# First part of an attention kernel: two tiles to a round, K K, transposes, V V

### Which function is being tuned?

```python
x = L0_attn_x                                  # (4, 4096, 1024) f32
xn = (x - mean) / sqrt(var + 1e-5)             # layernorm over the last axis
qkv = einsum('bsd,de->bse', xn, qkv_weights)   # weights (1024, 3072), 16 heads of 64
q, k, v = pre_q, pre_k, pre_v                  # k: (S, H, Dh) transposed, then reshaped to (-1, S, Dh)
a = softmax(causal(q @ k^T / 8)); s = a @ v
x_q = clip(round(xn / x_scale), -128, 127)     # x_scale = max(amax(|xn|), 1e-6) / 127 per row
g = silu((x_q @ weight_q.T) * x_scale * weight_scale + bias)
return x + s * g
```

### What was edited?

The loop of `first_part` takes two tiles a turn. K of both tiles comes first, with the scatter of the previous turn's second tile after them; then the transposes of the next two tiles, the scatter of the first K, V of the two tiles that lie four back, the statistics of two tiles, and the strewn entries of both indices. The statistics of tile 3 stand ahead of the loop. Operations, tiles and semaphores are as before.

```diff
--- before.py
+++ after.py
@@ -68,28 +68,38 @@
                  NT - 2: ("pm", NT - 3)}
         self.early = set(early.values())
         for e in (("load", 0), ("load", 1), ("wk",), ("load", 2), ("load", 3), ("stats", 0),
-                  ("stats", 1), ("cast",), ("norm", 0), ("norm", 1), ("wv",), ("stats", 2), ("tr", 0)):
+                  ("stats", 1), ("cast",), ("norm", 0), ("norm", 1), ("wv",), ("stats", 2), ("tr", 0), ("stats", 3)):
             add(e)
-        for i in range(NT):
+
+        for i in range(0, NT, 2):
             if i == 6:
                 add(("wq",))
             if i == 10:
                 add(("cst",))
-            if i + 1 < NT:
-                add(("tr", i + 1))
+            if i == 0:
+                add(("tr", 1))
             add(("kk", i))
-            if i + 2 < NT:
-                add(("norm", i + 2))
-            if i >= VLAG:
-                add(("vv", i - VLAG))
-            if i + 4 < NT:
-                add(("load", i + 4))
-            if i >= 1:
+            for j in (i + 2, i + 3):
+                if j < NT:
+                    add(("norm", j))
+            for j in (i, i + 1):
+                add(("load", j + 4)) if j + 4 < NT else None
+            add(("kk", i + 1))
+            if i >= 2:
                 add(("scat", i - 1))
-            if i + 3 < NT:
-                add(("stats", i + 3))
-            if i in early:
-                add(early[i])
+            for j in (i + 2, i + 3):
+                if j < NT:
+                    add(("tr", j))
+            add(("scat", i))
+            for j in (i - VLAG, i + 1 - VLAG):
+                if j >= 0:
+                    add(("vv", j))
+            for j in (i + 4, i + 5):
+                if j < NT:
+                    add(("stats", j))
+            for j in (i, i + 1):
+                if j in early:
+                    add(early[j])
             if i == NT - 2:
                 for k in range(8):
                     add(("q", self.NC - 1, 0, k))
```

### Where does the old version spend its time?

One profiled execution on the slowest core, in us unless ns is written; L12 is line 12 of the kernel. 1 busy time (PEld: TensorE's weight loads), 2 busy tenths in 40 slices (PEclk: granted clock), 3 DMA queues, 4 the chain that ended last, 5 costly groups with the idle time before them and its releaser, 6 DMA issues.

```text
span 716.6 us, 20158 instructions; the slowest of 8 cores (710.9 to 716.6 us)
## 1 busy us (share of the span) xinstructions
PE 648.2 (90%) x7680; PEld 350.0 (49%) x7680; DVE 327.4 (46%) x609; ACT 579.7 (81%) x675; POOL 212.3 (30%) x330
## 2 busy tenths in 40 slices
PE   0899999999999999999999989999998999999873
PEld 0766676654444444444444444454444444445442
DVE  1756666644644444443443334434434445444333
ACT  2344444428899999999999989999988999999982
POOL 2332222402222131322222232322313233334364
PEclk9999999999999999999999999999999999999995
DMA  7969435101120211211211221122222222132223
GB/s 235 198 149 271 146 125 177 60 17 60 46 89 3 90 46 45 61 41 50 61 57 35 61 59 48 43 61 60 61 60 60 59 61 61 46 104 60 61 77 101
DMA packets 47741, 57.43 MB, mean 80 GB/s; under 512 B 2336, under 2 KB 38176, under 8 KB 47648
## 3 DMA queue, kind: packets, MB, share of 16 engines
q1 hardware_dynamic: 44096, 52.44, 24.0%
q0 software_dynamic: 3120, 3.15, 2.9%
q10 hardware_dynamic: 432, 0.56, 0.3%
HBM read 49.32 MB, written 8.39 MB: 81 GB/s over the span
## 4 chain that ended last, share of the span: by engine, by line
PE 44%; ACT 38%; issue 9%; DMA 4%; POOL 2%; DVE 1%; SPq 0%; POOLq 0%; ACTq 0%; DVEq 0%
ACT eT L548 36%; PE sT L648 11%; PE O L667 10%; PE O L600 8%; PE sT L586 7%; PE pm L620 3%; DMA Wv<-wv 3%; PE pm L632 2%; DMA w8s<-wk 2%; ACT th L542 2%; PE pm L571 2%; PE pm L609 1%; POOL eT L417 1%; POOL z L411 1%; DVE on L514 0%
## 5 line engine op out<-in xcount | busy, mean ns | idle before, releaser
L548 ACT ACTIVATE eT<-sT 128x1024 bf16<-128x1024 f32 (+1 forms) x576 | 503.9, 973 | 29.2 <-PE sT L648 25.0
L667 PE MATMUL O<-v_aug,eT 128*128 128x65 bf16 x4224 | 220.7, 196 | 14.0 <-POOL eT L417 12.3
L667 PEld LDWEIGHTS O<-v_aug,eT 128*128 128x128 bf16 x4224 | 158.5, 98 | 122.8 <-issue 117.7
L648 PE MATMUL sT<-xnT,kT 64*128 64x512 bf16 (+3 forms) x896 | 168.5, 369 | 20.0 <-ACT eT L548 15.1
L648 PEld LDWEIGHTS sT<-xnT,kT 64*128 64x128 bf16 x896 | 48.9, 93 | 119.9 <-issue 113.6
L417 POOL TENSOR_SCALAR_AFFINE_SELECT eT<-eT 128x256 bf16<-128x256 bf16 x128 | 53.5, 438 | 157.4 <-ACT eT L548 156.1
L632 PE MATMUL pm<-w8s,xqT 128*128 128x512 bf16 x256 | 92.4, 381 | 0.9 <-DVE xqT L477 0.9
L620 PE MATMUL pm<-xnT,Wq 128*128 128x512 bf16 x256 | 91.8, 385 | 0.0
L491 DVE SCALAR_TENSOR_TENSOR z<-pm,xsc,wscB 128x512 f32<-128x512 f32 x32 | 24.0, 751 | 111.4 <-PE pm L632 111.2
L537 ACT ACTIVATE v_aug<-O 128x512 bf16<-128x512 f32 x32 | 19.2, 600 | 67.6 <-PE O L600 67.6
L426 POOL TENSOR_TENSOR outs<-on,xres 128x512 f32<-128x512 f32 x32 | 41.0, 1281 | 102.4 <-DVE on L514 98.1
(11 more groups left out here) (42 smaller groups left out, 434.9 us busy)
## 6 DMA issues: line engine op xcount, KB each, us to landing
xst<-x SPq DMA_DIRECT2D x32, 512.0 KB, 5.6
x<-x SPq DMA_DIRECT2D x32, 512.0 KB, 4.1
xres<-xr SPq DMA_DIRECT2D x32, 256.0 KB, 4.2
out<-outs SPq DMA_DIRECT2D x32, 256.0 KB, 2.6
Wq<-wk SPq DMA_DIRECT2D x2, 512.0 KB, 9.7
w8s<-wk SPq DMA_DIRECT2D x2, 512.0 KB, 12.0
Wv<-wv POOLq DMA_DIRECT2D x1, 1024.0 KB, 19.8
Wq<-wq POOLq DMA_DIRECT2D x1, 1024.0 KB, 17.5
```

What stands on the lines that cost most here:

```text
L548: a.activation(eT[u % NE][:].rearrange("p (b n) -> p b n", b=2)[:, :, o:512], sT[u % 2][:].rearrange("p (b n) -> p b n", b=2)[:, :, o:512] ...
L648: ins = t.matmul(sT[u % 2][:, 512 * h + o:512 * h + 512], kT[64 * h:64 * h + 64, P, 128 * jb:128 * jb + 128], qT[c][64 * h:64 * h + 64, P, ...
L667: ins = t.matmul(O[:, 512 * h + 65 * it:512 * h + 65 * it + 65], eT[u % NE][:, 512 * h + 128 * it:512 * h + 128 * it + 128], v_aug[:, jb, ...
```

### How fast was the old version?

| what | value |
|---|---|
| median of 3 runs | 716.74 us (716.63 to 718.22) |
| the profiled execution | 718.16 us; span of its slowest core 716.6 us |
| TensorE busy over the span | 648.2 us, 90% |
| ScalarE / VectorE / GpSimd busy | 579.7 / 327.4 / 212.3 us |
| TensorE busy in each 20 us stretch from 40 to 160 us | 20.00 us |
| VectorE busy in the stretch from 80 to 100 us | 12.82 us |
| TensorE, start of one tile's K to the next (85.40 to 89.55 us) | 4.15 us |
| TensorE waiting in 20 to 160 us: for `xnb`, for the load of Wv, for `xnT` | 2.9, 1.4, 0.4 us |

### Did it help?

Run time went up by 1.8%.

The kernel takes 730.62 us (median of 4 runs, 729.63 to 732.06) against 716.73 us before: ratio 1.0179, interval 1.0151 to 1.0207. Slower, as forecast, but by 12.8 us (by the ratio; the two medians lie 13.9 us apart) and not by 3, and outside the forecast range of 715 to 723.5 us.

What follows compares the result with a forecast made beforehand. The prediction took TensorE as the limit in the first part, fully busy from 40 to 160 us. It summed +4.7, -1.4, 0 and about -0.3 to +3 us, so 719.7 us, range 715 to 723.5.

Steps and rivals of the forecast that it cites:

- a wait late in the first part: Tile 28's normalisation and maximum fall in one round; VectorE's scatter and the next round's second K wait: +4.7 us.
- a wait for Wv: In the first part, the later V lets Wv land, so its 1.4 us wait may go: -1.4 us.
- the steady rounds: First-part rounds with statistics: VectorE's ring of 8.3 us equals two tiles' present time, so 0 us change.
- the last rounds: Rounds of the first part without statistics: a gain of about 0.3 us in all.
- that very ring: Second K waits for a scatter behind VectorE's copies, another scatter and two tiles' statistics: 8.3 us a round.
- the spared seams: Seams between K, V and transposes, three a pair instead of six: 0.2 us a pair, not realised while statistics last.
- The other side: Ring closes faster, seams give 0.4 us in each of 14 pairs, 5.6 us; with Wv about 714.5 us; faster 0.16.

### Why was the prediction right in direction and wrong in size?

The prediction added up four terms: +4.7 us for a wait late in the first part, -1.4 at the start for a wait for Wv that a later V would spare, 0 in the steady rounds and -0.3 in the last rounds, which have no statistics. That made +3 us. Measured were +12.8 us by the ratio of 1.0179; the stretches of one core give +12.4. Of the 9.4 us that this core lost beyond the sum, 6.4 stand at the start, 2.4 late in the part and 0.6 in the steady rounds.

- **Main cause.** Two entries for tile 28, its normalisation on GpSimd and its row maximum on VectorE, had been one tile apart and fell in one round of pairs. VectorE waited 2.82 us for GpSimd, the scatter that stood behind it in VectorE's order came late, K waited 4.89 us, and TensorE then worked at a granted clock of 0.50 for 5 to 6 us. From the 29th tile's K to the first scores the kernel took 29.8 us instead of 23.0, 6.8 of the 12.4 us that were lost on a core. With the maximum alone moved one round on, that stretch was 23.65 us, the granted clock there stayed at 1.00, and the ratio to before fell from 1.0179 to 1.0072.
- **That wait was forecast rightly:** 4.7 us, from the chain of statistics (1.5), the normalisation (1.2), the maximum (1.2) and small steps (0.8); it measured 4.89. The 0.8 stands in no row that the prediction names, but the trace of the kernel after has it: from the end of the maximum at 144.53 us to the scatter at 145.33.
- **The clock was left out.** The sum counted the wait and took the work behind it at its usual length. The work behind it ran at a granted clock of 0.50 and cost 2.7 us more on the profiled core: K 3.55 us for 1.87, the transposes 1.68 for 0.90, V 3.79 for 3.55. On the core of the 12.4 us it cost 2.1. The Trainium skill, "TensorE: Matmul & The Clock Gate", section "What's actually happening", has the same two levels, 1.2 GHz when TensorE has been idle and 2.4 GHz when it has been busy; the trace agrees, with 0.50 behind the wait and 1.00 from 152 us on.
- **The step that failed most was the start.** The prediction gave it -1.4 us, for the wait for Wv. The wait did go, but only two of the eight cores had one (1.4 and 0.8 us). Instead the start, from the first transposes to the seventh tile's K, lost 5.0 us on the core of the 12.4 us, and 4.5 in the mean of the eight. Its rounds have no V, so the pair's transposes are followed at once by the next K, which needs a scatter that VectorE does only after two copies; the second K waits for a scatter behind two tiles' statistics. Four such waits came to 7.1 us, where the kernel before waited 1.8. The prediction had summed that very ring, for steady rounds only. With the maximum moved and the first four tiles taken one to a turn again, the start was 3.25 us shorter and the ratio 1.0036, against 1.0072 with the maximum moved alone.
- **The steady rounds were forecast rightly:** a ring of 8.3 us through VectorE, as long as two tiles before, so that the spared seams bring nothing. It measured 8.32 against 8.29. When the second scatter was put ahead of the statistics, the ring did not get shorter: the round became 8.61 us, with the second transposes waiting for their normalised tile.
- **The last rounds gained nothing:** put at -0.3 us, the stretch from the 29th tile's K to the first scores was still 0.6 us longer than before when the maximum was moved, with one wait of 0.72 us for a scatter.
- **Why pairs make the clash dear.** In the kernel before, normalisation and maximum of tile 28 did not meet. When the normalisation was moved there into the turn of the maximum, VectorE waited the same 2.8 us, but a K only 0.98 us and the next transposes 1.27, the clock did not fall, and the ratio was 1.0036. With one tile to a turn a scatter is done 2.7 us before the K that needs it starts; with pairs the second scatter is done 0.2 us before (107.80 us; the K's weight loads start at 108.02).
- **The other side** (seams saved in every pair, 714.5 us) did not come: the round through VectorE is as long as two tiles were. What the seams alone would give was not measured.
- **Still open.** Cores differ by some us, at least in part by when their loads of x land. On the slowest core of the profiled run a late load cost a K 1.89 us more. That was read from the trace and not tried by itself. Nor is the cause shown of the 0.36% that is left with both repairs: on the cores compared, 1.7 us stand in the start, 0.6 in the steady rounds and 0.6 behind them.

### What carries over to other kernels?

When an order is changed from one tile to two, follow each in-order engine through a whole round and write down what stands between the result that the next matmul needs and the moment it is made; then do it again for the first rounds and the last ones, where other work is missing or added. Side work that fits in while an engine has slack can cost its full length once that engine closes the ring: here one wait of VectorE for GpSimd cost TensorE 2.25 us with one tile to a turn and 4.89 with two. A wait of TensorE of some microseconds is to be priced with the slower work behind it, here 2.1 to 2.7 us.

### What was not expected of the hardware?

The clock also fell where no single wait was as long. With both scatters ahead of the statistics, transposes waited 1.19 and 0.88 us and a K 1.65 us, with little work between them (first line: 2 us with 0.61 us busy, at full clock). Granted clock on core 4 of that kernel (stretch, its length, TensorE busy with the count of its matmuls, clock, DMA's share and GB/s):

```profile
34.00:36.00 2.00, 0.61 (x8) 1.00 0.21 37
36.00:38.00 2.00, 1.01 (x8) 0.55 0.84 268
38.90:40.00 1.10, 1.09 (x12) 0.50 0.45 183
```

The pair of K behind them took 44.52 - 38.91 = 5.61 us instead of 3.62. With the maximum moved alone, the clock fell on core 0 as well, to 0.50 between 34 and 36 us, behind waits of 1.80 and 2.42 us with a K of 1.94 us between them. In the change itself four waits of 1.64 to 1.84 us with a K of 1.94 us, or a K and transposes, between them left the K at its full pace.
